# A macaron block with relative-position attention on one core: GpSimd's and the prologue's steps in another order, and the third FFN pass's last steps put between others in the tail

## The chip, the cores and the metric

The kernel runs on one core of a Trainium2 chip. The metric is the device time of one execution in microseconds (us), the median of several runs. Five instruction streams run side by side and meet only at semaphores: TensorE (PE; its weight loads are shown as PEld), VectorE (DVE), ScalarE (ACT), GpSimd (POOL) and SyncE (SP), which here issues nearly all DMAs.

## The reference

```
x = x + 0.5 * ffn(layernorm(x))            # x: 2 batches of 1024 rows, 128 channels, float32
x = x + attention(layernorm(x))            # 16 heads of 8 channels, 4 key/value groups
x = x + 0.5 * ffn(layernorm(x))

attention: scores = q @ k.T + bias         # bias[q, k] = q . E[clip(k - q, -127, 127) + 127]
           softmax over the 1024 keys, times v, then Wo
ffn:       s = x @ Win + bin               # 64 channels m
           h[m, j] = relu(s[m] * W1[m, j] + b1[m, j])        # j = 0..15
           g[m] = sum_j h[m, j] * W2[m, j] + b2[m];  out = g @ Wout + bout
```

## The kernel before, in words

**Passes.** Each FFN runs once per batch, as passes r = 0 and 1 (first FFN), 2 and 3 (second FFN). The 16 hidden units j of a pass are shared out: TensorE sums some of them through diagonal weights (L1201) from relus that ScalarE makes (L798); VectorE sums the others (`hidden_sum`, L984), of which four come from ScalarE and the rest it makes itself by two steps (L969, L972). `g_total` (L992) adds both sums and `widen` (L1210) multiplies with Wout; `residual` (L1001) adds the result to x.

**Attention.** The 32 (batch, head) pairs are 16 units u of two heads. A unit has 8 row blocks of 128 queries, so there are 128 "slots" n; a slot of the main loop computes one block of transposed scores of four tiles (L1308 and L1317, then ScalarE's exponentials, L857) and the product of the block before with v (`weigh`, L1331). The same slot n also looks ahead: `scores` (L1291) of slot n + 11, whose maxima VectorE takes (L1071 for the near tiles, which have a bias, L1074 for the far ones), and `qe` (L1272) of block n + 27, the products of queries with the position table, which ScalarE copies to `qe_stage` (L850).

**The way of the bias.** For a unit, `store_qe` (L511) writes a quarter of `qe_stage` to DRAM and `load_skewed` (L522) reads it back along shifted rows into `bias`. GpSimd keeps the last column (`keep_last`, L650) and sets both edges of each quarter right (`fix`, four instructions L664, L666, L668, L671). Near scores (L1071) of rows 0 to 3 of a unit need quarters 0 and 1, those of rows 4 to 7 quarters 2 and 3.

**The way of the maxima.** When a unit's 8 blocks are scored, VectorE forms `row_max` (`unit_max`, L1083), GpSimd splits it into three bf16 parts (`max_rests`, L677 to L683), TensorE turns them to rows (`max_to_rows`, L1340), VectorE copies these (L1089) and SP puts them below the queries in `q_set` (L528). For unit v + 1 this lies in slot 8v + 5, three slots before the exponentials of that unit begin.

**Order.** Every engine's program is written out by hand. SP and GpSimd have one loop over v = 0..15 for the units; TensorE, ScalarE and VectorE call `slot(n)` for n from -11. Before the slots, the far scores of unit 0 (`FAR`, 16 tiles) run beside the last steps of pass 1. In slots -11 to -1 also the projections of batch 1 run (`second_batch`, `scale_q`, `shift_k`); ScalarE cuts them into parts (`cut`, L821), GpSimd makes the rests (`rests_of_parts`, L694; `last_parts`, L700), and SP stores them (`store_q(1, i)`, `store_k(1, i)`).

## Time and profile before

| what | value |
|---|---|
| median of 3 runs | 556.95 us (556.83 to 557.96) |
| the profiled execution | 558.27 us, of which the span of its instructions is 556.2 us |
| busy, share of the span | PE 86%, DVE 79%, ACT 70%, POOL 38% |
| DMA | 102.18 MB, 184 GB/s over the span |

The profiled execution is 1.3 us above the median. A busy TensorE is not one at its peak: its instructions overlap, and their time also depends on the clock granted to it. In the rows below, a time in square brackets behind a row is the idle time of the engine just before it and what ended it.

### The profile page before, as it was taken

How to read it: one execution, taken by the hardware profiler on the slowest of the kernel's cores; microseconds unless marked ns; L12 is line 12 of the kernel's file. 1: busy time of each engine (PE TensorE's matmuls, PEld its weight loads, DVE VectorE, ACT ScalarE, POOL GpSimd, SP SyncE). 2: the span in 40 equal slices, each digit the busy share in tenths (PEclk: the TensorE clock that was granted, in tenths of full speed). 3: DMA queues.
4: the chain of work that ended last, by engine and by line, in shares of the span. 5: the costliest groups of instructions: out<-in, count | busy, mean ns of one | idle time of the engine just before them, and what ended most of it. 6: DMA issues, size and time to landing. Idle time of an engine off the chain costs nothing.

```text
span 556.2 us, 12795 instructions
## 1 busy us (share of the span) xinstructions
PE 477.9 (86%) x4656; PEld 244.9 (44%) x4656; DVE 439.1 (79%) x1123; ACT 390.2 (70%) x731; POOL 211.6 (38%) x435
## 2 busy tenths in 40 slices
PE   2984667795999799799979997997999999999566
PEld 1442223352555355445535543554455554443422
DVE  5878584884899699779959995997799899867573
ACT  1863332684899699689959995996899777888043
POOL 5910139774424453333335334433333450120030
PEclk9998556577999899889979997999899999999758
DMA  4007898689949587695959595776859540000011
GB/s 120 1 1 218 246 354 290 205 264 314 285 132 312 169 279 234 193 272 169 312 172 335 155 283 186 244 236 191 276 160 324 175 156 4 4 2 1 0 38 39
DMA packets 82281, 102.18 MB, mean 184 GB/s; under 512 B 4890, under 2 KB 78330, under 8 KB 82218
## 3 DMA queue, kind: packets, MB, share of 16 engines
q1 hardware_dynamic: 81426, 100.86, 58.0%
q8 instruction: 37, 0.61, 0.5%
q10 hardware_dynamic: 792, 0.50, 0.4%
q14 instruction: 26, 0.21, 0.1%
HBM read 61.52 MB, written 39.44 MB: 182 GB/s over the span
## 4 chain that ended last, share of the span: by engine, by line
PE 54%; DMA 15%; DVE 13%; POOL 7%; ACT 5%; issue 4%; SPq 1%; DVEq 0%; ACTq 0%; POOLq 0%
PE ps L1331 15%; DMA bias<-qe_dram 11%; PE ps L1308 9%; PE ps L1317 9%; PE ps L1291 7%; PE ps L1201 4%; DVE far_max L1074 2%; DVE score_copy L1071 2%; POOL bias L668 2%; ACT probs L857 2%; PE ps L1272 2%; DMA qe_dram<-qe_stage 2%; DMA k<-k_rows 2%; POOL bias L664 1%; DVE bias L984 1%
## 5 line engine op out<-in xcount | busy, mean ns | idle before, releaser
L857 ACT ACTIVATE probs<-ps 128x512 f32<-128x512 f32 x512 | 279.2, 614 | 65.5 <-PE ps L1317 64.8
L1074 DVE TENSOR_REDUCE far_max<-ps 128x1 f32<-128x512 f32 x256 | 174.4, 687 | 35.2 <-PE ps L1291 33.7
L1291 PE MATMUL ps<-k,q 48*128 48x512 bf16 (+3 forms) x704 | 192.4, 348 | 10.0 <-DVE far_max L1074 5.3
L1308 PEld LDWEIGHTS ps<-ident,bias 64*128 64x128 f32 x1408 | 127.6, 143 | 121.1 <-ACT probs L857 93.4
L1071 DVE CUSTOM_DVE_ANT_0 score_copy<-ps,bias 128x512 bf16<-128x512 f32 x256 | 166.1, 685 | 14.7 <-PE ps L1291 10.1
L1317 PE MATMUL ps<-q,k 51*128 51x128 bf16 (+3 forms) x896 | 177.1, 296 | 0.0
L1308 PE MATMUL ps<-ident,bias 64*128 64x64 f32 x1408 | 163.2, 237 | 6.6 <-ACT qe_stage L850 5.6
L1331 PE MATMUL ps<-probs,v_all 128*32 128x512 f32 x1024 | 142.0, 628 | 1.8 <-ACT probs L857 1.6
L664 POOL TENSOR_SCALAR_AFFINE_SELECT bias<-bias 128x384 f32<-128x384 f32 (+1 forms) x64 | 37.1, 580 | 172.7 <-DMA bias<-qe_dram 172.7
L850 ACT COPY qe_stage<-ps 128x512 f32<-128x512 f32 x128 | 73.8, 584 | 38.6 <-PE ps L1272 31.6
L1317 PEld LDWEIGHTS ps<-q,k 51*128 51x128 bf16 x896 | 73.8, 102 | 0.0
L1291 PEld LDWEIGHTS ps<-k,q 48*128 48x128 bf16 x704 | 59.0, 96 | 28.8 <-DVE far_max L1074 14.1
L1272 PE MATMUL ps<-e_rows,q 48*128 48x256 bf16 x256 | 54.9, 307 | 10.0 <-DMA q<-q_rows 7.2
L668 POOL TENSOR_TENSOR bias<-bias,q_last 128x512 f32<-128x512 f32 (+1 forms) x64 | 59.8, 934 | 0.0
L671 POOL TENSOR_SCALAR_AFFINE_SELECT bias<-bias 128x512 f32<-128x512 f32 (+1 forms) x64 | 37.1, 580 | 4.7
L619 POOL TENSOR_TENSOR norms<-norms,minus_half 128x4 f32<-128x4 f32 x12 | 12.1, 1025 | 63.6 <-DVE norms L938 63.6
L1201 PE MATMUL ps<-qe_stage,w_diag 128*128 128x512 f32 x64 | 34.6, 689 | 1.9 <-ACT qe_stage L798 1.9
L1331 PEld LDWEIGHTS ps<-probs,v_all 128*32 128x32 f32 x1024 | 20.4, 109 | 32.6 <-ACT qe_stage L850 17.2
L1272 PEld LDWEIGHTS ps<-e_rows,q 48*128 48x128 bf16 x256 | 23.2, 101 | 16.2 <-issue 8.8
L650 POOL COPY q_last<-qe_stage 128x4 f32<-128x4 f32 x64 | 10.6, 189 | 32.4 <-ACT qe_stage L850 32.3
L1201 PEld LDWEIGHTS ps<-qe_stage,w_diag 128*128 128x128 f32 x64 | 13.3, 220 | 20.6 <-issue 19.2
L1177 PE MATMUL ps<-ident,bias 128*128 128x128 f32 x48 | 11.1, 395 | 12.6 <-DVE bias L946 12.6
(102 smaller groups left out, 363.1 us busy)
## 6 DMA issues: line engine op xcount, KB each, us to landing
bias<-qe_dram SPq DMA_DIRECT2D x64, 768.0 KB, 7.0
qe_dram<-qe_stage SPq DMA_DIRECT2D x64, 512.0 KB, 8.7
q<-q_rows SPq DMA_DIRECT2D x32, 192.0 KB, 5.6
k<-k_rows SPq DMA_DIRECT2D x32, 102.0 KB
bias<-in_x SPq DMA_DIRECT2D x2, 512.0 KB, 6.0
out<-bias SPq DMA_DIRECT2D x4, 256.0 KB, 2.5
q_rows<-bias SPq DMA_DIRECT2D x1, 768.0 KB, 3.6
q_rows<-late_rows SPq DMA_DIRECT2D x1, 768.0 KB, 8.5
```

Source lines behind the costliest of these rows:

```text
L664: pool.affine_select(out=left, in_=left, compare_op=ALU.is_ge, fill=0.0, base=-1, pattern=[[0, left.shape[1]], [1, P]], channel_multiplier ...
L668: pool.tensor_tensor(right, right, kept.broadcast_to([P, right.shape[1], P]), ALU.subtract).then_inc(bias_fixing, 1)
L850: act.copy(qe_stage[:, h, qt:qt + 2, :].rearrange("p t w -> p (t w)"), ps[:, from_bank, :]).then_inc(t_freed, 1)
L857: act.activation(probs[:, 4 * (n % 2) + t, :], ps[:, from_bank, :], ACT.Exp).then_inc(t_freed, 1)
L1071: dve.tensor_tensor_reduce(score_copy[:, t, :], ps[:, from_bank, :], bias[:, s, h, qt, :], 1.0, -3.0e38, ALU.add, ALU.max, near_max[:, par ...
L1074: dve.tensor_reduce(far_max[:, par, tile:tile + 1], ps[:, from_bank, :], AX_X, ALU.max).then_inc(s_freed, 1)
L1201: pe.matmul(ps[:, FFN_HIDDEN[r], :], w2_diag[:, j, :], hidden[:, n % 4, :], start=(j == 0), stop=(j == PE_UNITS[r] - 1)).then_inc(h_used, 1)
L1272: last = pe.matmul(ps[:, entry[1], QEW * i:QEW * i + QEW], q_set[rows, s, h, P * (qt + i):P * (qt + i) + P], e_rows[rows, :], start=True, ...
L1291: yield pe.matmul(out, q_set[rows, s, h, P * qt:P * qt + P], keys, start=True, stop=True)
L1308: yield pe.matmul(out_all[:, h, 64 * i:64 * i + 64], bias[rows, s, h, qt, w:w + P], ident[rows, 64 * g:64 * g + 64], is_transpose=True, st ...
L1317: yield pe.matmul(out_all[:, :, 64 * a:64 * b].rearrange("p h (t q) -> p h t q", q=64), k_set[rows, ks, variant, P * kt:P * kt + P], queri ...
L1331: last = pe.matmul(ps[strip:strip + 32, OUT_BANK, :], v_all[:, u // QT, u // 2 % G, kt, :], probs[:, 4 * (n % 2) + t, :], start=(kt == 0), ...
```

## The change

It touches no arithmetic and no instruction's size but one: the first two loads of `k_set` for unit 0 take all 1024 keys at once (two DMAs in place of four). All else is order, engine by engine:

- GpSimd: in the loop `max_rests(v + 1)` stands ahead of `fix(v + 2, 2..3)` for every v (before: only for v = 0). Ahead of the loop `fix(0, ...)` comes before `keep_last(1, ...)`, and `fix(1, 2..3)` after `rests_of_parts()`.
- SP: `load_q(2)` and `load_q(3)` after the stores of unit 1; `store_qe(3, 0)` and `store_qe(3, 1)` between the stores of batch 1's parts.
- The prologue on TensorE, ScalarE and VectorE: `transposes(3)` and its copies ahead of the first slot, the projections of batch 1 one slot at a time, `cut(0)` in slot -3, `place_v(1)` in slot -3.
- The tail: VectorE's last two of the 13 units of pass 2 (`IN_SLOTS` is 11) after its last `normalise` and after the copy of `at_t`; `g_total(2)` between the moments and the normalising of pass 3; `residual(2)` after `hidden_sum(3)`; TensorE's `widen(2)` after `bottleneck(3)`.

```diff
@@ SP @@
             sp.wait_ge(pads_written, 48)
-            load_k(0, 0)
-            load_k(0, 1)
-            load_q(2)
+            for base in (0, HB):
+                sp.dma_start(k_set[base:base + KM, 0, :, :], k_rows[0, :, :, 0, :]).then_inc(k_loaded[0], 16)
             for quarter in range(4):
                 store_qe(0, quarter)
             load_skewed(0, 0)
             load_skewed(0, 1)
-            load_q(3)
             for quarter in range(4):
                 store_qe(1, quarter)
+            load_q(2)
+            load_q(3)
...
             for i in range(3):
+                if i == 1:
+                    store_qe(3, 0)
+                if i == 2:
+                    store_qe(3, 1)
                 sp.wait_ge(*((q_cut_by_act, i + 1) if i < 2 else (q_rest_by_pool, 2)))
                 store_q(1, i)
...
             load_skewed(2, 1)
-            store_qe(3, 0)
@@ GpSimd @@
             rstd_of(3)
             for quarter in range(4):
+                fix(0, quarter)
+            for quarter in range(4):
                 keep_last(1, quarter)
-            for quarter in range(4):
-                fix(0, quarter)
...
-            for quarter in range(4):
+            for quarter in range(2):
                 fix(1, quarter)
             for quarter in range(4):
                 keep_last(2, quarter)
             max_rests(0)
             rests_of_parts()
+            for quarter in range(2, 4):
+                fix(1, quarter)
...
-                if v == 0:
-                    max_rests(1)
+                if v + 1 < UNITS:
+                    max_rests(v + 1)
                 if v + 2 < UNITS:
                     for quarter in range(2, 4):
                         fix(v + 2, quarter)
-                if 0 < v and v + 1 < UNITS:
-                    max_rests(v + 1)
@@ ScalarE @@
-                if n == -S_LEAD + 1:
-                    xn_t_copy(3)
...
-                if n == -S_LEAD + 3:
+                if n == -S_LEAD + 5:
                     shift_k(1)
-                if n == -S_LEAD + 4:
+                if n == -3:
                     cut(0)
@@ VectorE @@
-                    hidden_sum(2)
-                if n == SLOTS:
-                    g_total(2)
+                    hidden_sum(2, range(IN_SLOTS))
...
+            hidden_sum(2, [IN_SLOTS])
             dve.wait_ge(at_in_psum, 2)
...
+            hidden_sum(2, [IN_SLOTS + 1])
...
-            layer_norm(5, x1_of[1])
+            moments(5, x1_of[1])
+            g_total(2)
+            normalised(5, x1_of[1])
             xn_t_copy(5)
+            hidden_sum(3)
             residual(2, xn[0])
-            hidden_sum(3)
             g_total(3)
@@ TensorE @@
-            qe(8)
-            qe(9)
-            for i in range(FAR_FIRST, len(FAR)):
+            for i in range(FAR_FIRST, FAR_NEXT):
                 far(i)
-                if i >= len(FAR) - 6:
-                    qe(i - len(FAR) + Q_FIRST)
+            for j in range(8, Q_FIRST):
+                qe(j)
+            for i in range(FAR_NEXT, len(FAR)):
+                far(i)
+            transposes(3)
...
-            widen(2)
             transposes(5)
             bottleneck(3)
+            widen(2)
```

What moves, on GpSimd, in one pass of the loop (an odd or even v alike): before, the four steps of `max_rests` (`max_part`, `max_rest` from `row_max`) stand behind the eight of the two fixes.

```order
L650 COPY q_last<-qe_stage 128x4 x2
L664 AFFINE_SELECT bias<-bias 128x4x128
L666 MEMSET bias 128x128
L668 TENSOR_TENSOR bias<-bias,q_last 128x3x128
L671 AFFINE_SELECT bias<-bias 128x3x128
L664 AFFINE_SELECT bias<-bias 128x4x128
L666 MEMSET bias 128x128
L668 TENSOR_TENSOR bias<-bias,q_last 128x3x128
L671 AFFINE_SELECT bias<-bias 128x3x128
L677 CAST max_part<-row_max 128x16
L679 TENSOR_TENSOR max_rest<-row_max,max_part 128x16
```

After the change, at the same place of the loop (line numbers there are some 7 higher):

```order
L657 COPY q_last<-qe_stage 128x4 x2
L684 CAST max_part<-row_max 128x16
L686 TENSOR_TENSOR max_rest<-row_max,max_part 128x16
L688 CAST max_part<-max_rest 128x16
L690 TENSOR_TENSOR max_part<-max_rest,max_part 128x16
L671 AFFINE_SELECT bias<-bias 128x4x128
L673 MEMSET bias 128x128
L675 TENSOR_TENSOR bias<-bias,q_last 128x3x128
L678 AFFINE_SELECT bias<-bias 128x3x128
```

The split of the maxima no longer stands behind the fixes, which wait for a load from DRAM; the fixes now stand behind the split, which waits for `row_max`.

SP's queue between the first scores and the loop, before (stores of batch 1's parts to `q_rows` and `k_rows`, then the second half of unit 2's bias, then three quarters of `qe_stage`, of which the first two are unit 3's quarters 0 and 1):

```order
L475 DMA q_rows<-late_rows 128x3x1024
L481 DMA k_rows<-attn 64x3x1024
L475 DMA q_rows<-late_rows 128x2x1024
L481 DMA k_rows<-attn 64x2x1024
L475 DMA q_rows<-late_rows 128x1024
L481 DMA k_rows<-attn 64x1024
L522 DMA bias<-qe_dram 128x4x384 x2
L511 DMA qe_dram<-qe_stage 128x4x256 x3
```

and after:

```order
L477 DMA q_rows<-late_rows 128x3x1024
L483 DMA k_rows<-attn 64x3x1024
L513 DMA qe_dram<-qe_stage 128x4x256
L477 DMA q_rows<-late_rows 128x2x1024
L483 DMA k_rows<-attn 64x2x1024
L513 DMA qe_dram<-qe_stage 128x4x256
L477 DMA q_rows<-late_rows 128x1024
L483 DMA k_rows<-attn 64x1024
L524 DMA bias<-qe_dram 128x4x384 x2
L513 DMA qe_dram<-qe_stage 128x4x256
```

Two of the three stores now stand ahead of the last parts of batch 1, which wait for GpSimd.

VectorE in the tail, before, from its last own hidden unit of pass 2 to the normalising of pass 3 (`o_recip` and `attn` are the last unit's `normalise`):

```order
L969 TENSOR_SCALAR bias<-bias,w_chan 128x512
L972 TENSOR_SCALAR bias<-bias 128x512
L984 SCALAR_TENSOR_TENSOR bias<-bias,w_chan 128x512
L992 SCALAR_TENSOR_TENSOR bias<-ps,w_chan,bias 128x512
L1096 RECIPROCAL o_recip<-ps 128x16
L1109 TENSOR_TENSOR attn<-ps,o_recip 128x2x4x8 x2
L1159 COPY at_t<-ps 128x2x4x64
L1114 TENSOR_TENSOR x<-ps,x 128x512 x2
```

and after:

```order
L1103 RECIPROCAL o_recip<-ps 128x16
L1116 TENSOR_TENSOR attn<-ps,o_recip 128x2x4x8 x2
L976 TENSOR_SCALAR bias<-bias,w_chan 128x512
L979 TENSOR_SCALAR bias<-bias 128x512
L991 SCALAR_TENSOR_TENSOR bias<-bias,w_chan 128x512
L1164 COPY at_t<-ps 128x2x4x64
L976 TENSOR_SCALAR bias<-bias,w_chan 128x512
L979 TENSOR_SCALAR bias<-bias 128x512
L991 SCALAR_TENSOR_TENSOR bias<-bias,w_chan 128x512
L1121 TENSOR_TENSOR x<-ps,x 128x512 x2
```

Six instructions of hidden units that stood ahead of `normalise` now stand behind it, three on each side of the copy of `at_t`.

## Rows read from the trace of the kernel before

**Rows 1.** The page's first line.

```profile
span 556.2 us, 12795 instructions
```

**Rows 2.** Waits of the whole span: us in total, times, longest us.

```profile
PE ps L1340 <- POOL max_part L683: 17.5, 7, 3.7
```

**Rows 3.** Timeline of GpSimd, loop pass v = 6: start us, us, instruction.

```profile
279.77 0.64 POOL L664 TENSOR_SCALAR_AFFINE_SELECT bias<-bias 128x512 f32<-128x512 f32 x1 [7.21 <-DMA bias<-qe_dram]
...
284.02 0.20 POOL L677 CAST max_part<-row_max 128x16 bf16<-128x16 f32 x1
...
284.86 0.22 POOL L683 TENSOR_TENSOR max_part<-max_rest,max_part 128x16 bf16<-128x16 f32 x1
```

**Rows 4.** Timelines of VectorE and of TensorE at the same place.

```profile
280.48 0.17 DVE L1083 TENSOR_TENSOR row_max<-near_max,far_max 128x16 f32<-128x16 f32 x1
...
278.33 1.06 PE L1331 MATMUL ps<-probs,v_all 128*32 128x512 f32 x8
281.05 1.07 PE L1331 MATMUL ps<-probs,v_all 128*32 128x512 f32 x8
285.22 0.27 PE L1340 MATMUL ps<-ident,max_part 128*48 128x128 bf16 x1 [3.11 <-POOL max_part L683]
```

**Rows 5.** Timeline of TensorE: `max_to_rows` of units 1, 2, 6, 8 and 12.

```profile
128.24 0.24 PE L1340 MATMUL ps<-ident,max_part 128*48 128x128 bf16 x1
159.34 0.24 PE L1340 MATMUL ps<-ident,max_part 128*48 128x128 bf16 x1
259.51 0.24 PE L1340 MATMUL ps<-ident,max_part 128*48 128x128 bf16 x1
310.24 0.24 PE L1340 MATMUL ps<-ident,max_part 128*48 128x128 bf16 x1
412.80 0.24 PE L1340 MATMUL ps<-ident,max_part 128*48 128x128 bf16 x1
```

**Rows 6.** Windows: us, busy (instructions) of PE, PEld, DVE, ACT, POOL, PEclk, DMA share, GB/s.

```profile
259.50:281.90 22.40, 22.33 (x277) 11.99 (x273) 20.91 (x54) 20.80 (x42) 6.95 (x16) 1.00 0.86 258
281.90:285.20 3.30, 0.21 (x4) 0.01 (x1) 0.64 (x3) 0.57 (x2) 3.00 (x11) 0.88 0.11 40
285.20:288.50 3.30, 3.28 (x31) 2.29 (x35) 2.26 (x7) 2.01 (x4) 0.14 (x2) 0.50 0.07 14
```

**Rows 7.** Timelines of SP's queue and of ScalarE in loop pass v = 0.

```profile
124.06 1.44 SPq L511 DMA_DIRECT2D qe_dram<-qe_stage  x2
...
133.45 0.59 ACT L850 COPY qe_stage<-ps 128x512 f32<-128x512 f32 x1 [6.74 <-DMA qe_dram<-qe_stage]
```

**Rows 8.** Prologue: one piece of the chain of waits, then GpSimd's and VectorE's timelines.

```profile
55.64 8.41 DMA k<-k_rows
...
81.26 0.53 POOL L664 TENSOR_SCALAR_AFFINE_SELECT bias<-bias 128x384 f32<-128x384 f32 x1
...
86.14 0.69 DVE L1071 CUSTOM_DVE_ANT_0 score_copy<-ps,bias 128x512 bf16<-128x512 f32 x1 [1.63 <-POOL bias L671]
...
104.25 0.18 DVE L1083 TENSOR_TENSOR row_max<-near_max,far_max 128x16 f32<-128x16 f32 x1
```

**Rows 9.** Tail: timelines of TensorE and VectorE, then a window (columns of rows 6).

```profile
515.19 0.60 PE L1348 MATMUL ps<-ident,o_raw 128*128 128x128 f32 x4
...
527.00 1.71 PE L1210 MATMUL ps<-w_chan,bias 64*128 64x128 f32 x16
...
519.91 0.25 DVE L1096 RECIPROCAL o_recip<-ps 128x16 f32<-128x16 f32 x1
530.97 0.86 DVE L946 TENSOR_SCALAR bias<-x,norms 128x128 f32<-128x128 f32 x3 [0.65 <-POOL norms L619]
548.99 0.75 DVE L992 SCALAR_TENSOR_TENSOR late_rows<-ps,w_chan,late_rows 128x512 f32<-128x512 f32 x1 [2.45 <-PE ps L1201]
...
536.50:538.20 1.70, 0.00 (x0) 0.02 (x1) 0.91 (x2) 1.64 (x3) 0.00 (x0) 0.50 0.71 220
538.20:543.50 5.30, 5.29 (x7) 2.15 (x8) 4.23 (x8) 5.30 (x8) 0.00 (x0) 0.50 0.00 0
```

More of the change, by code:

```diff
@@ L74 @@
 SUM_SLOT = RELU_SLOT + len(RELUS)
+IN_SLOTS = len(DVE_ORDER[2]) - 2
 assert sum(RELUS) == len(ACT_ORDER[2]) and SUM_SLOT <= SLOTS
@@ L85 @@
 FAR = tuple((sc, t) for sc in range(QT) for t in (2, 3))
-FAR_FIRST = 6
+FAR_FIRST, FAR_NEXT = 6, 9
 def staged_in(n):
@@ L581, in _ @@
                 if v + 3 < UNITS:
-                    store_qe(v + 3, 1)
+                    if v:
+                        store_qe(v + 3, 1)
                     store_qe(v + 3, 2)
@@ L902, in _ @@
                 stage_qe(j)
+            xn_t_copy(3)
             for n in range(-S_LEAD, SLOTS + 1):
@@ L956, in xn_t_copy, with hidden_sum @@
                 dve.tensor_copy(xn_t[b][:, BANK:T], ps[:, NORM_BANKS[r][1], :]).then_inc(xnt_by_dve, 1)
-            def hidden_sum(r):
+            def hidden_sum(r, some=None):
                 b = r % B
                 dve.wait_ge(s_by_act, r + 1)
-                for i, j in enumerate(DVE_ORDER[r]):
+                for i in some or range(len(DVE_ORDER[r])):
+                    j = DVE_ORDER[r][i]
                     n = dve_units_before(r) + i
@@ L1130, in slot @@
                     unit_max((n + S_LEAD) // QT)
-                if n == -S_LEAD:
-                    xn_t_copy(3)
-                if n == -S_LEAD + 5:
+                if n == -S_LEAD + 8:
                     place_v(1)
@@ L1148, in _ @@
             moments(3, x1_of[1])
-            for sc, t in FAR[FAR_FIRST:FAR_FIRST + 2]:
+            for sc, t in FAR[FAR_FIRST:FAR_NEXT]:
                 score_max(sc, t)
             normalised(3, x1_of[1])
-            for sc, t in FAR[FAR_FIRST + 2:]:
+            for sc, t in FAR[FAR_NEXT:]:
                 score_max(sc, t)
+            xn_t_copy(3)
             for n in range(-S_LEAD, SLOTS + 2):
                 slot(n)
+            hidden_sum(2, [IN_SLOTS])
             dve.wait_ge(at_in_psum, 2)
@@ L1237, in second_batch @@
             def second_batch(n, t):
-                piece = 4 * (n + S_LEAD) + t
-                if piece in (5, 7):
-                    project_q(1, [(piece - 5) // 2])
-                if piece in (9, 11):
-                    project_k(1, [(piece - 9) // 2])
-                if 13 <= piece < 17:
-                    project_v(1, range(2 * (piece - 13), 2 * (piece - 13) + 2))
+                if t != 1:
+                    return
+                if n + S_LEAD in (1, 2):
+                    project_q(1, [n + S_LEAD - 1])
+                if n + S_LEAD in (3, 4):
+                    project_k(1, [n + S_LEAD - 3])
+                if n + S_LEAD in (5, 6):
+                    first = 4 * (n + S_LEAD - 5)
+                    project_v(1, range(first, first + 4))
             pe.wait_ge(ident_ready, 1)
@@ L1283, in scores @@
                 if sc % (2 * QT) == 0 and t == (0 if sc else 2):
-                    pe.wait_ge(k_loaded[ks], 16 * K_LOADS * (u // 2 // KSETS + 1))
+                    pe.wait_ge(k_loaded[ks], 16 * K_LOADS * (u // 2 // KSETS + 1) - (32 if ks == 0 else 0))
                 wait_bank(pe, entry)
@@ L1411, in slot @@
                     second_batch(n, t)
-                if n == -S_LEAD:
-                    transposes(3)
                 if n == -1:
```

## The prediction

> **What bounds the kernel now.** I read the page first (its span is all the time but some 2 us [rows 1]), then the waits, then single engines' timelines where the chain of waits leaves TensorE. Over most of the span no engine waits long: in the unit from 259.5 to 281.9 us TensorE is busy for 22.33 of 22.40 us at the full clock, VectorE for 20.91, ScalarE for 20.80 [rows 6]. There a slot takes 281.05 - 278.33 = 2.72 us from one `weigh` to the next [rows 4], which ScalarE's four exponentials and one copy nearly fill.
>
> What interrupts this is one wait, TensorE's `max_to_rows` for GpSimd: 17.5 us in 7 waits [rows 2]. The place for unit 7 shows why. `row_max` is there at 280.48 and TensorE has issued all it has ahead of `max_to_rows` by 282.1 [rows 4]. GpSimd, however, stands in `fix(8, 2)`, whose load landed only at 279.77, works through both fixes, and starts `max_rests` at 284.02 [rows 3]. TensorE resumes at 285.22 [rows 4], and then at half rate: the granted clock is 0.50 (1.2 GHz) from 285.2 to 288.5, after 3 idle us [rows 6].
>
> **The change part by part.**
>
> *GpSimd's order in the loop.* `max_rests` now goes first. Had it waited for `row_max` alone, it would have ended at 280.48 + 0.2 + (284.86 + 0.22 - 284.02) = 281.7 [rows 3, 4], before TensorE asks at 282.1. So the whole stall goes at this place, and the clock stays up. The price of a unit without a stall is 282.12 - 259.51 = 22.6 us [rows 4, 5]. The ten units from `max_to_rows` at 159.34 to that at 412.80 took 253.5 us [rows 5]; ten times 22.6 is 226.0. **Gain 27.5 us.** Of this 16.7 are the stalls themselves (the 17.5 of [rows 2] less two short waits outside these units or below 0.6 us), and the rest is what the unit after each pays at the lower clock: 310.24 - 285.22 = 25.0 against 22.6 [rows 5]. Bounds: 17 if no clock time came back, 28.5 if the short stall and its trail after 412.8 go as well.
>
> What is now queued behind `max_rests` on GpSimd: both fixes of the second half of unit v + 2. They take 284.02 - 279.77 = 4.25 us [rows 3]. They used to end just before the maxima and now end about 4.3 us after. VectorE needs them four slots after `max_to_rows`, 4 x 2.72 = 10.9 us less the part of the slot already past, say 9.7. Cover 5 us. Where the load lands earlier (odd v) the fixes are held back some 7 us by `row_max`, and they too end 4.3 us after it: same cover. If it is gone, VectorE's near scores wait, then TensorE.
>
> *`store_qe(3, 0)` and `(3, 1)` earlier.* Before, they were issued at 124.06, after the last parts of batch 1, and ScalarE waited 6.74 us for the first of them to land before it could reuse `qe_stage` at 133.45 [rows 7]. The unit from 128.24 to 159.34 took 31.1 us [rows 5], 8.5 over 22.6. Now the first is issued between the stores of parts 0 and 1, over ten us earlier, more than the 6.74 missing. `keep_last(3, 0)`, which the same copy of ScalarE also needs, is not moved and ends shortly before, so I take **8 us**; bounds 6.7 (the bare wait) and 8.5.
>
> *The prologue.* Four pieces, none of them seen alone in this trace. (a) The first far scores waited for k, 8.41 us after the last of four loads [rows 8]; now there are two, and no load of q behind them. Gain 0 to 3.4 us (the time that TensorE stood idle there), taken as 2. (b) GpSimd began `fix(0, 0)` at 81.26, behind the kept columns of unit 1 [rows 8]; now it begins as soon as unit 0's bias has landed, several us earlier, and VectorE's waits for it (the second of them 1.63 [rows 8]) go. In their place VectorE waits for `transposes(3)`, now ahead of the slots: net 2. (c) The cuts of batch 1 leave ScalarE's path in slot -7 and TensorE's work is less broken up, which also raises its clock: 2. (d) `fix(1, 2..3)` stands behind `rests_of_parts` and q of unit 2 is loaded later: 0 to 3 lost, inside (c). Together **6 us**. Bounds: a loss of 3, if (d) comes in full and nothing else does; a gain of 12, if VectorE, which ends unit 0 with `row_max` at 104.25 [rows 8], runs its 16 near tiles of 0.69 us without a pause from where the first would be without GpSimd's wait (86.14 - 1.63 - 0.69 = 83.8, so to 94.9) and slots -3 to 1 gain 2 at the full clock.
>
> *The tail.* TensorE turned the last unit's output from 515.19 to 515.79; VectorE took it at 519.91, after two hidden units and the total [rows 9]. Now it takes it at 515.8: 4.1 earlier. The two units fall into VectorE's waits for TensorE's transposes and projections. `g_total(2)`, 0.75 us (as long as the same instruction at 548.99), fills the 0.65 us in which VectorE waited for GpSimd's power [rows 9]: cost 0.1. `residual(2)`, two instructions of about 0.65, falls into VectorE's 2.45 us wait for TensorE's last hidden sum [rows 9]: no cost unless TensorE speeds up by more than 1.1. `widen(2)`, 1.71 us of TensorE, falls between `bottleneck(3)` and the first relu, where TensorE did nothing for 1.70 us [rows 9]; it costs 0 to 0.2 and keeps TensorE busy ahead of the hidden sum, whose first 5.3 us ran at clock 0.50 [rows 9]. If this shortens to 2 us, ScalarE's relus limit the rest and up to 1.4 us are gained; I take 0.5. **4.5 us**; bounds 3.3 and 5.5.
>
> The Trainium skill, "TensorE: Matmul & The Clock Gate", section "What's actually happening", says that the clock goes up only after TensorE was busy for a while and falls when it was idle, and by it the filled gap would bring the whole 1.4 us, the total 47.
>
> **Sum.** 27.5 + 8 + 6 + 4.5 = 46 us off the profiled execution's 558.27, so 512.3; less the 1.3 us by which that lies above the median, **511 us**. All lower bounds: 17 + 6.7 - 3 + 3.3 = 24 us, a median of 533. All upper: 28.5 + 8.5 + 12 + 5.5 = 54.5, 502.5.
>
> **The rivals.**
>
> *The DMA takes part of it back.* In the unit of [rows 6] the DMA engines moved 258 GB/s at a share of 0.86, and then rested during the stall at 0.11 and 0.07. Without stalls the next unit's traffic follows at once. If the loads and stores, and no longer ScalarE, set the pace, say 24 us a unit, ten units lose 14 us: 525. For it: nearly full shares in the middle of the unit. Against: a rest remains even at 22.6, since the share is below 1, and `load_skewed` has 5 us of cover. 17%.
>
> *The order in the loop does nothing.* `max_rests` needs `row_max`; if that came late too, the stall would stay and only 18 us of the other parts would come: 538. Against: it was there 3.5 us before `max_rests` began [rows 3, 4], in the longest waits by the same pattern. 4%.
>
> *Slower.* GpSimd's fixes, now behind the maxima, come late for VectorE's near scores in every unit. The place is slot 8v + 9. It begins to cost when the second half's load lands more than 5 us later than at 279.77, and it decides against the change when each of 14 units loses 46 / 14 = 3.3 us beyond that cover. At 5 us beyond it, 70 us are lost against 46 gained: 557 + 24 = 581. Against it: nothing in the change makes these loads start later within their slot. 3%.
>
> **How the numbers follow.** My forecast, 503 to 520 us: 67%. Below 503 (more clock, more in the prologue): 8%. Between 520 and 537 (DMA, or several lower bounds together): 18%. 537 to 556: 4%. Slower: 3%. The range 503 to 527 takes in the forecast and the larger part of the DMA case, some 80%. A measurement of this kernel tells 0.2% (1.1 us) from no change; faster than that 95%, within it 2%, slower 3%.
>
> **What the changed kernel's profile would show.** GpSimd's `max_part` starts right after `row_max` in every unit; TensorE's wait for it is gone from the list of waits; the `max_to_rows` are 22.6 us apart with the clock at 1.00; ScalarE has no long wait for `qe_dram`; `row_max` of unit 0 comes at about 98; VectorE's `o_recip` follows TensorE's turn at once. I would be wrong if VectorE's near scores waited for GpSimd's fixes, if ScalarE's copies waited for stores again, or if the distance of `max_to_rows` were 24 us or more.

## The result, and the profile after

The changed kernel takes 513.76 us (median of 4 runs, 511.83 to 516.34), the kernel before beside it on the same chip 557.46 (556.83 to 564.38). The ratio is 0.919, with a 95% interval of 0.911 to 0.928. Forecast were 511.0 us, in a range of 503 to 527. The profiled execution of the changed kernel is its slowest, 516.34 us with a span of 514.5; the sums below are made between this and the 556.2 of [rows 1], so 41.7 us.

The wait of [rows 2] is no longer in the list; 0.30 us of it are left, at unit 15. GpSimd now waits for VectorE in all 16 units, and less for the bias (45.6 us in all, before 172.7). Waits of the whole span (us in total, times, longest us):

```profile
POOL max_part L684 <- DVE row_max L1090: 133.0, 16, 16.3
...
POOL bias L671 <- DMA bias<-qe_dram: 45.6, 25, 3.7
```

The same place as in [rows 3, 4], timelines of GpSimd, VectorE and TensorE:

```profile
263.73 0.20 POOL L684 CAST max_part<-row_max 128x16 bf16<-128x16 f32 x1 [8.69 <-DVE row_max L1090]
264.58 0.22 POOL L690 TENSOR_TENSOR max_part<-max_rest,max_part 128x16 bf16<-128x16 f32 x1
264.75 0.64 POOL L671 TENSOR_SCALAR_AFFINE_SELECT bias<-bias 128x512 f32<-128x512 f32 x1
...
263.49 0.17 DVE L1090 TENSOR_TENSOR row_max<-near_max,far_max 128x16 f32<-128x16 f32 x1
...
265.06 0.24 PE L1351 MATMUL ps<-ident,max_part 128*48 128x128 bf16 x1
```

`max_part` follows `row_max` at once, and TensorE no longer idles ahead of `max_to_rows`. The windows of this unit and of the 3.3 us behind it, against [rows 6] (columns as there), show the clock at its full level (1.00) where it was 0.50, and no gap in the DMA's work ahead of it:

```profile
242.52:265.06 22.54, 22.47 (x278) 12.00 (x274) 21.04 (x54) 20.93 (x42) 10.09 (x25) 1.00 0.88 258
265.06:268.36 3.30, 3.30 (x47) 2.09 (x44) 3.11 (x8) 2.97 (x6) 3.23 (x7) 1.00 0.17 54
```

`max_to_rows` of units 1, 2 and 12, as in [rows 5], and of unit 15:

```profile
129.35 0.24 PE L1351 MATMUL ps<-ident,max_part 128*48 128x128 bf16 x1
152.38 0.24 PE L1351 MATMUL ps<-ident,max_part 128*48 128x128 bf16 x1
377.74 0.24 PE L1351 MATMUL ps<-ident,max_part 128*48 128x128 bf16 x1
446.93 0.22 PE L1351 MATMUL ps<-ident,max_part 128*48 128x128 bf16 x1 [0.30 <-POOL max_part L690]
```

From these the 41.7 us split without a remainder. Before, unit 15's `max_to_rows` was at 482.57.

| stretch | before | after | gained | forecast |
|---|---|---|---|---|
| start to unit 1 (prologue) | 128.24 | 129.35 | -1.1 | 6 |
| unit 1 to 2 (stores) | 31.10 | 23.03 | 8.1 | 8 |
| unit 2 to 12 (loop) | 253.46 | 225.36 | 28.1 | 27.5 |
| unit 12 to 15 | 69.77 | 69.19 | 0.6 | none |
| unit 15 to the end (tail) | 73.63 | 67.57 | 6.1 | 4.5 |

Three things in the prologue were not foreseen. First, the clock: at 30 us, ahead of every moved step, TensorE's `widen(0)` took 3.00 us in this execution and 1.68 in that of before, and all that follows is 2.55 us late. Second, VectorE's normalising of pass 3 took 4.88 us in place of 2.13 while GpSimd, now early, worked at its fixes. Third, ScalarE waited again for a store of `qe_stage`, now of unit 2. Timelines of VectorE, GpSimd and ScalarE:

```profile
76.61 4.88 DVE L952 TENSOR_SCALAR bias<-x,norms 128x128 f32<-128x128 f32 x8
87.09 0.68 DVE L1078 CUSTOM_DVE_ANT_0 score_copy<-ps,bias 128x512 bf16<-128x512 f32 x1
102.29 0.18 DVE L1090 TENSOR_TENSOR row_max<-near_max,far_max 128x16 f32<-128x16 f32 x1
...
76.52 0.53 POOL L671 TENSOR_SCALAR_AFFINE_SELECT bias<-bias 128x384 f32<-128x384 f32 x1
...
105.87 0.59 ACT L857 COPY qe_stage<-ps 128x512 f32<-128x512 f32 x1 [4.55 <-DMA qe_dram<-qe_stage]
```

The tail, as in [rows 9], timelines of VectorE and TensorE:

```profile
480.19 0.26 DVE L1103 RECIPROCAL o_recip<-ps 128x16 f32<-128x16 f32 x1 [0.49 <-PE ps L1359]
507.33 0.75 DVE L999 SCALAR_TENSOR_TENSOR late_rows<-ps,w_chan,late_rows 128x512 f32<-128x512 f32 x1 [1.28 <-PE ps L1209]
...
483.28 2.02 PE L1370 MATMUL ps<-w_row,at_t 128*128 128x128 f32 x16 [1.24 <-DVE at_t L1164]
494.65 3.09 PE L1218 MATMUL ps<-w_chan,bias 64*128 64x128 f32 x16
```

`o_recip` follows TensorE's turn after 0.49 us, and VectorE still has 1.28 us to wait at the end, where it had 2.45.

### The profile page after: what moved, and what is told of

Same layout as the page of the kernel before. It is cut to its first block, busy times and chain, and to the rows that moved or that the text cites. A ratio compares the mean times of both kernels' runs of the same rounds, so it can differ in the third digit from the quotient of the medians.

```text
span 514.5 us, 12793 instructions
## 1 busy us (share of the span) xinstructions
PE 462.7 (90%) x4656; PEld 237.0 (46%) x4656; DVE 438.8 (85%) x1123; ACT 389.3 (76%) x731; POOL 211.1 (41%) x435
## 4 chain that ended last, share of the span: by engine, by line
PE 68%; DVE 14%; DMA 5%; ACT 5%; issue 4%; POOL 1%; SPq 1%; ACTq 0%; DVEq 0%; POOLq 0%
PE ps L1342 22%; PE ps L1319 12%; PE ps L1328 12%; PE ps L1302 7%; PE ps L1209 4%; DVE far_max L1081 3%; ACT probs L864 3%; DVE score_copy L1078 2%; PE ps L1218 2%; PE ps L1359 2%; DMA k<-k_rows 2%; DMA qe_dram<-qe_stage 2%; PE ps L1282 2%; PE ps L1185 2%; DVE bias L991 2%
## 5 line engine op out<-in xcount | busy, mean ns | idle before, releaser
L1302 PE MATMUL ps<-k,q 48*128 48x512 bf16 (+3 forms) x704 | 184.2, 336 | 10.1 <-DVE far_max L1081 5.4
L1319 PEld LDWEIGHTS ps<-ident,bias 64*128 64x128 f32 x1408 | 123.9, 139 | 113.1 <-ACT probs L864 97.6
L1328 PE MATMUL ps<-q,k 51*128 51x128 bf16 (+3 forms) x896 | 173.1, 287 | 0.0
L1319 PE MATMUL ps<-ident,bias 64*128 64x64 f32 x1408 | 161.1, 233 | 3.2 <-DMA q<-max_row 1.2
L1342 PE MATMUL ps<-probs,v_all 128*32 128x512 f32 x1024 | 137.2, 608 | 1.8 <-ACT probs L864 1.6
L1328 PEld LDWEIGHTS ps<-q,k 51*128 51x128 bf16 x896 | 72.3, 99 | 0.0
L1302 PEld LDWEIGHTS ps<-k,q 48*128 48x128 bf16 x704 | 57.4, 94 | 26.8 <-DVE far_max L1081 12.8
L1282 PE MATMUL ps<-e_rows,q 48*128 48x256 bf16 x256 | 50.6, 290 | 8.8 <-DMA q<-q_rows 7.0
L684 POOL CAST max_part<-row_max 128x16 bf16<-128x16 f32 x16 | 3.2, 198 | 133.0 <-DVE row_max L1090 133.0
L671 POOL TENSOR_SCALAR_AFFINE_SELECT bias<-bias 128x384 f32<-128x384 f32 (+1 forms) x64 | 37.1, 580 | 45.9 <-DMA bias<-qe_dram 45.6
L1282 PEld LDWEIGHTS ps<-e_rows,q 48*128 48x128 bf16 x256 | 21.7, 97 | 18.5 <-issue 9.9
L657 POOL COPY q_last<-qe_stage 128x4 f32<-128x4 f32 x64 | 10.3, 188 | 31.1 <-ACT qe_stage L857 31.0
```

Source lines behind the costliest of these rows:

```text
L671: pool.affine_select(out=left, in_=left, compare_op=ALU.is_ge, fill=0.0, base=-1, pattern=[[0, left.shape[1]], [1, P]], channel_multiplier ...
L1282: last = pe.matmul(ps[:, entry[1], QEW * i:QEW * i + QEW], q_set[rows, s, h, P * (qt + i):P * (qt + i) + P], e_rows[rows, :], start=True, ...
L1302: yield pe.matmul(out, q_set[rows, s, h, P * qt:P * qt + P], keys, start=True, stop=True)
L1319: yield pe.matmul(out_all[:, h, 64 * i:64 * i + 64], bias[rows, s, h, qt, w:w + P], ident[rows, 64 * g:64 * g + 64], is_transpose=True, st ...
L1328: yield pe.matmul(out_all[:, :, 64 * a:64 * b].rearrange("p h (t q) -> p h t q", q=64), k_set[rows, ks, variant, P * kt:P * kt + P], queri ...
L1342: last = pe.matmul(ps[strip:strip + 32, OUT_BANK, :], v_all[:, u // QT, u // 2 % G, kt, :], probs[:, 4 * (n % 2) + t, :], start=(kt == 0), ...
```

## The experiments

All were timed in five rounds beside the kernel before. Its medians there were 559.2 to 560.1 us, 2 to 3 us above those shown so far, so kernels of different sets are best compared by their ratios.

**The parts one by one.** Three kernels make one part of the change each in the kernel before; a fourth is the changed kernel with the old prologue.

```diff
 loop_only, GpSimd
-                if v == 0:
-                    max_rests(1)
+                if v + 1 < UNITS:
+                    max_rests(v + 1)
                 if v + 2 < UNITS:
                     for quarter in range(2, 4):
                         fix(v + 2, quarter)
-                if 0 < v and v + 1 < UNITS:
-                    max_rests(v + 1)
```

> The kernel before with one edit: GpSimd's max_rests(v + 1) ahead of fix(v + 2, 2..3) in its loop. Theory (the terms of the sum add up, and between max_to_rows of units 2 and 12 only this part acts): 28 us faster, 529 to 530 us, TensorE's wait for max_part gone, its max_to_rows 22.5 us apart from unit 2 on. Rival (part of the 28.1 us that the trace after shows in those ten units comes from the earlier stores of the bias or from the prologue, because each shifts where loads land): 15 to 22 us faster, 535 to 542 us, with a remaining wait of TensorE for GpSimd or for the DMA.

Measured: 528.13 us, ratio 0.944 (0.940 to 0.948), some 31 us less. From unit 2 to unit 12:

```profile
157.32 0.24 PE L1338 MATMUL ps<-ident,max_part 128*48 128x128 bf16 x1
382.65 0.24 PE L1338 MATMUL ps<-ident,max_part 128*48 128x128 bf16 x1
```

These are 225.3 us, 28.1 less than before and the same as in the changed kernel. The rival is out: this gain needs no other part. Between the two traces some 3.5 us more are gained: 1.4 in unit 1 to 2 (29.7 against 31.1), 1.0 in the tail, and 0.6 each up to unit 1 and from unit 12 to 15. Nothing shows that the edit made those outside the loop.

```diff
 stores_only, SP
             for i in range(3):
+                if i == 1:
+                    store_qe(3, 0)
+                if i == 2:
+                    store_qe(3, 1)
...
             load_skewed(2, 1)
-            store_qe(3, 0)
```

> The kernel before with only SP's two stores store_qe(3, 0) and (3, 1) put between those of batch 1's parts. Theory: ScalarE's wait of 6.7 us for the DMA of qe_dram goes, the unit from max_to_rows of unit 1 to that of unit 2 gets 8 us shorter (31.1 to 23.1), the time 8 us shorter, 549 us. Rival (with GpSimd's old order of the loop the next stall takes it back, since what is late there is set by the loads): 0 to 4 us faster, 553 to 557 us.

Measured: 551.02 us, ratio 0.984 (0.981 to 0.988), 9 us less. Unit 1 to 2 took 22.8 us (127.18 to 149.97), the ten units behind it 253.9 against 253.5. Nothing is taken back.

```diff
 tail_only, VectorE (TensorE's widen(2) behind bottleneck(3) as well)
                 if n == RELU_SLOT:
-                    hidden_sum(2)
-                if n == SLOTS:
-                    g_total(2)
+                    hidden_sum(2, range(IN_SLOTS))
...
-            layer_norm(5, x1_of[1])
+            moments(5, x1_of[1])
+            g_total(2)
+            normalised(5, x1_of[1])
             xn_t_copy(5)
+            hidden_sum(3)
             residual(2, xn[0])
-            hidden_sum(3)
```

> The kernel before with the tail of the changed one alone (two hidden units and the total of pass 2 moved on VectorE, widen(2) behind bottleneck(3) on TensorE, residual(2) behind the hidden units). Theory: from max_to_rows of unit 15 to the end 6 us less, as between the two traces (73.6 to 67.6 us), so 551 us. Rival (1.6 of these 6 us are TensorE's clock, which differs from run to run and not by the change): 4.5 us faster, 552.5 us.

Measured: 553.27 us, ratio 0.990 (0.985 to 0.994), which holds both theories. In its own trace the tail is 6.7 us shorter than before, but the span only 4.3: from unit 2 to unit 15 it took 327.5 us against 323.2, with eight stalls of TensorE for GpSimd in place of seven. The traces of all runs tell more. From `max_to_rows` of unit 15 to the end the old tail took 72.7 to 73.9 us in three traces, the changed one 67.0 to 69.6 in ten, with means of 73.4 and 68.4. So it gives 5.0 us, and the 6.1 of the profiled pair are near its upper end. One cause of the spread is seen in TensorE's projection, here in the kernel fix0_after_norm below, with the window around it (columns as in [rows 6]):

```profile
480.31 3.53 PE L1371 MATMUL ps<-w_row,at_t 128*128 128x128 f32 x16 [1.24 <-DVE at_t L1165]
...
480.30:483.90 3.60, 3.53 (x16) 3.35 (x16) 2.21 (x5) 0.00 (x0) 0.00 (x0) 0.56 0.00 0
```

In eight traces the same 16 instructions took 2.0 us and VectorE's normalising began 42.3 us behind unit 15's `max_to_rows`, in three 3.5 us and 43.8 (48.4 before, where they took 3.57). The granted clock during them was 1.00 in the profiled execution of the changed kernel, 0.56 in fix0_after_norm and 0.54 before. With the projection at its old pace the rows are ready 4.6 us earlier, by the steps that the prediction counts; the other 1.5 are clock.

The fourth kernel takes the prologue's hunks out of the changed kernel, those of SP ahead of the batch 1 stores, of GpSimd ahead of its loop, and of the first slots.

> The changed kernel with the prologue of the kernel before: everything ahead of batch 1's stores as before, only the loop's order, the two stores and the tail as changed. Theory (the new prologue brings nothing, the traces show max_to_rows of unit 1 1.1 us later with it, of which 2.5 us stood already at 46 us, before any moved step, and is clock that varies): 1 to 2 us slower than the changed kernel's 513.8, that is 514 to 516 us. Rival 1 (the prologue loses as much as the profiled execution shows, 1.1 us): 512 to 513 us. Rival 2 (the prologue does bring the predicted 6 us, and the profiled execution was an untypical one): 518 to 520 us.

Measured: 515.14 us, ratio 0.920 (0.917 to 0.924).

**The prologue.** The changed kernel once more:

> The changed kernel itself once more. It tells whether the 2.5 us by which its first 46 us are longer than in every trace with the old prologue (46.1 against 42.9 to 43.6 us to SP's first store of batch 0's parts) belong to one execution's clock or to the kernel. Theory (clock of one execution): the store is issued at 43 to 44 us, and the median is 511 to 513 us, beside 515 us for the kernel with the old prologue. Rival (it belongs to the kernel): 46 us again, and 513 to 515 us.

Measured: 513.75 us, ratio 0.918 (0.914 to 0.923). SP's first store came at 43.27 us: the 2.5 us belong to an execution. In 30 to 40 us TensorE's granted clock was 1.00 here and, on average, 0.66 in the profiled execution shown above. So the new prologue is worth some 1.4 us by the medians, where the intervals overlap. The table compares traces from SP's first store of batch 0's parts (the mark), which takes the early clock out; "u0" is `max_to_rows` of unit 0, and so on.

| kernel | mark | mark to u0 | u0 to u1 | u1 to u2 | mark to u2 | median us |
|---|---|---|---|---|---|---|
| before | 43.57 | 62.1 | 22.5 | 31.1 | 115.8 | 557 to 560 |
| stores_only | 42.95 | 61.9 | 22.4 | 22.8 | 107.0 | 551.0 |
| old_prologue | 43.24 | 61.3 | 23.6 | 22.5 | 107.4 | 515.1 |
| changed, profiled | 46.12 | 57.6 | 25.6 | 23.0 | 106.3 | 513.8 |
| changed_again | 43.27 | 57.0 | 25.5 | 22.8 | 105.2 | 513.8 |
| widen2_first (tail edited) | 43.15 | 57.4 | 27.0 | 22.5 | 106.8 | 514.3 |
| fix0_after_norm | 43.12 | 54.4 | 28.5 | 23.5 | 106.3 | 514.7 |
| cut0_first | 43.60 | 57.5 | 23.7 | 22.5 | 103.8 | 513.1 |
| both | 43.34 | 54.1 | 28.2 | 22.5 | 104.8 | 512.1 |
| stores2_early | 46.08 | 54.4 | 26.0 | 25.0 | 105.4 | 513.1 |
| last_parts_first | 43.24 | 54.3 | 24.1 | 28.1 | 106.4 | 515.7 |

Row by row: the new prologue brings 4 us up to unit 0 and loses 2 to 4 of them in the unit behind it. Up to unit 2 the two kernels with the old prologue and the early stores took 107.0 and 107.4 us, the three executions of the new one 105.2 to 106.8. So it gains about 1 us, and single traces of one prologue differ by 1.6 us, which is as much as most differences in this table.

What stops the gain is seen at ScalarE's first copy that reuses the part of `qe_stage` of which unit 2's store must have landed. Here it is in old_prologue; the changed kernel's is the last row of the prologue's timelines above.

```profile
102.77 0.59 ACT L854 COPY qe_stage<-ps 128x512 f32<-128x512 f32 x1 [0.85 <-DMA qe_dram<-qe_stage]
```

In ten of the fourteen traces, five with the old prologue and five with the new, this copy begins 59.1 to 60.7 us behind the mark. (The other four are cut0_first, both and the two made from both, below, which move it or what it waits for.) With the new prologue SP issues the first of unit 2's four stores only 1 to 3 us earlier (51.1 to 51.9 us behind the mark, against 52.9 to 54.1), and the copy then follows this issue by 7.9 to 8.5 us, where the old prologue's waits for the store end after 6.2 to 6.8. What ScalarE does earlier just lengthens its wait, from 0.4 to 1.5 us to 4.6 to 7.8. Most of the edits below move a gain to a place further down.

```diff
 fix0_after_norm, GpSimd
             rstd_of(3)
+            pool.wait_ge(xn_ready, 4 * QT)
             for quarter in range(4):
                 fix(0, quarter)
```

> The changed kernel with one wait more: GpSimd begins fix(0, ...) only when VectorE has normalised pass 3. Theory (VectorE's eight 128x128 instructions took 4.9 us in place of 2.1 because GpSimd worked on SBUF beside them, and they stand on the path): they take 2.1 to 2.2 us, the first near scores come 2.7 us earlier relative to the start of the normalising (7.8 in place of 10.5 us), and the time is 1 to 3 us shorter than the changed kernel's. Rival 1 (contention it is not; GpSimd merely starts later): 4.9 us stay and the time is the same or up to 2 us longer. Rival 2 (the time gained there is lost again to SP's queue and ScalarE's wait for the store of unit 2): 2.1 us, but no change of the total within 1 us.

Measured: 514.67 us, ratio 0.921 (0.916 to 0.925). VectorE's, GpSimd's and ScalarE's timelines:

```profile
73.85 2.13 DVE L953 TENSOR_SCALAR bias<-x,norms 128x128 f32<-128x128 f32 x8
81.58 0.68 DVE L1079 CUSTOM_DVE_ANT_0 score_copy<-ps,bias 128x512 bf16<-128x512 f32 x1
...
76.05 0.53 POOL L671 TENSOR_SCALAR_AFFINE_SELECT bias<-bias 128x384 f32<-128x384 f32 x1 [2.26 <-DVE bias L953]
...
102.82 0.59 ACT L858 COPY qe_stage<-ps 128x512 f32<-128x512 f32 x1 [7.83 <-DMA qe_dram<-qe_stage]
```

The normalising takes 2.13 us again, and the near scores begin 7.7 us behind its start in place of 10.5. So the slowdown came from GpSimd's work beside it: it is 4.86 to 4.88 us in all five traces with the fixes beside it and 2.13 in the nine others. But rival 2 holds for the total: ScalarE's wait for the store grew from 4.55 to 7.83 us, and the copy comes at 102.8, where changed_again has it at 102.35.

```diff
 cut0_first, ScalarE
             def slot(n):
+                if n == -3:
+                    cut(0)
                 for j in staged_in(n):
                     stage_qe(j)
...
-                if n == -3:
-                    cut(0)
```

> The changed kernel with ScalarE's cut(0), two casts of 1.05 us, ahead of the two copies to qe_stage in slot -3 and not behind them. Theory (ScalarE waits 4.55 us in that slot for the first store of unit 2's qe_stage, which takes about 8 us from issue to landing, and the casts do not need it): the wait shrinks to 2.5 us, GpSimd's rests and ScalarE's cut(1) come earlier, max_to_rows of unit 1 comes 2 to 3.5 us earlier after that of unit 0 (22.5 to 23.6 in place of 25.6 us), and the time falls by 2 to 3 us. Rival (slots 0 to 5 are bound by TensorE's and VectorE's work, so that the wait is hidden): 25.6 us stay, no change of the total.

Measured: 513.09 us, ratio 0.917 (0.912 to 0.922). Unit 0 to 1 falls to 23.7 us, as the theory said, and unit 2 comes 1.4 to 3.0 us earlier than with the same prologue in the table. But the median falls by 0.7 in place of 2 to 3, which is inside the spread. The tail of this trace is one of the three long ones.

> The changed kernel with both edits, GpSimd's wait ahead of fix(0, ...) and ScalarE's cut(0) first in slot -3. Theory: the gains add, 3 to 5.5 us shorter than the changed kernel's median, 508 to 510.5 us. Rival (SP's queue, which issues without a pause from 78 to 103 us there, brings the stores of unit 2 no earlier, so the first gain turns into a longer wait of ScalarE): only the gain of the second edit, 2 to 3 us.

Measured: 512.05 us (511.37 to 513.13), ratio 0.916 (0.912 to 0.920). The first gain turned into a longer wait (u0 to u1 28.2), as the rival said. It is the lowest median of all, 1.7 us below changed_again in the same set, though the two intervals overlap.

```diff
 stores2_early, SP (on top of both)
             load_q(2)
-            load_q(3)
...
             load_skewed(1, 1)
-            load_k(1, 0)
-            load_k(1, 1)
-            load_q(4)
+            load_q(3)
             for quarter in range(4):
                 store_qe(2, quarter)
             max_rows(0)
+            load_k(1, 0)
+            load_k(1, 1)
             sp.wait_ge(x_new, 4)
             load_skewed(2, 0)
+            load_q(4)
```

> The kernel 'both' with SP's queue in another order: the four stores of unit 2's qe_stage stand ahead of the loads of k for group 1 and of q for unit 4 (about 11 us of issuing), and q of unit 3 behind unit 1's bias. Theory (what holds slots -3 to 0 in every variant is that SP issues the first of these stores only at 94.5 us, after those loads, while ScalarE has filled its first two blocks at 90.3): the store is issued at 90.3 to 91 us, ScalarE's copy of block 24 comes at 98 to 99.5 in place of 102.9 us, the first exponentials of slot 0 at 104.5 to 106 in place of 109.0, and the time is 3 to 4.5 us shorter than that of both (512.05), 507.5 to 509. Rival 1 (the DMA engines, which moved 350 to 390 GB/s from 55 to 108 us, are the limit, and the order of the same bytes changes little): copy of block 24 at 101 to 103, 0 to 1.5 us. Rival 2 (the later loads make unit 2's scores wait): a new wait of TensorE for k at slot 5 and 1 to 5 us slower.

Measured: 513.10 us, ratio 0.917 (0.913 to 0.921). Up to slot 0 the theory holds: the first exponentials came 61.3 us behind the mark (107.41) in place of 65.7. Then it was lost. ScalarE and TensorE now wait for GpSimd in slots 4 and 5 (rows of ScalarE, GpSimd, TensorE):

```profile
125.32 0.58 ACT L858 COPY qe_stage<-ps 128x512 f32<-128x512 f32 x1 [3.34 <-POOL q_last L657]
...
119.66 2.14 POOL L707 TENSOR_TENSOR late_rows<-bias,late_rows 128x1024 bf16<-128x1024 f32 x1
...
126.47 0.27 PE L1352 MATMUL ps<-ident,max_part 128*48 128x128 bf16 x1 [2.89 <-POOL max_part L690]
```

GpSimd had idled 5.08 us for unit 2's bias, with `last_parts` queued behind the fixes. Neither rival had named this wait. So, on top:

```diff
 last_parts_first, GpSimd
             clear_rest(2, 0)
+            keep_last(3, 0)
+            last_parts()
             for quarter in range(2):
                 fix(2, quarter)
-            last_parts()
...
             clear_rest(2, 1)
-            keep_last(3, 0)
```

> The kernel 'stores2_early' with GpSimd's last_parts() (two subtractions of 2.1 us) and keep_last(3, 0) ahead of fix(2, 0..1). There GpSimd stood idle for 5.1 us until unit 2's bias had landed, then did the fixes, then last_parts, and was so 3.3 us late for row_max of unit 1 and for q_last of unit 3; the 4.4 us gained up to slot 0 were gone by max_to_rows of unit 2. Theory (last_parts fits into those 5.1 idle us): TensorE's 2.9 us wait for max_part of unit 1 and ScalarE's 3.3 us wait for q_last go, the distance of max_to_rows of units 1 and 2 falls from 25.0 to 22.5 to 23 us, that from SP's first store of batch 0's parts to max_to_rows of unit 2 from 105.4 to 101 to 102.5 us, and the time is 3 to 4 us shorter than with stores2_early (513.1), 509 to 510 us. Rival (the next thing is then late, the loads of k for group 1 or of unit 2's bias, which stand at the DMA queues): a wait of TensorE or VectorE for the DMA or for fix(2, 0) of 2 us or more in slots 5 to 9, and 512 to 513 us.

Measured: 515.74 us, ratio 0.923 (0.919 to 0.926), against 0.917 with stores2_early; the intervals just meet, so it is no faster and probably slower. GpSimd's delay went (u1 comes 78.4 us behind the mark in place of 80.4), and TensorE then waited for the next transfer, the row maxima that SP had issued at 122.99:

```profile
131.89 0.27 PE L1320 MATMUL ps<-ident,bias 64*128 64x64 f32 x1 [3.88 <-DMA q<-max_row]
```

The rival, the DMA queues. Windows of this kernel for 110 to 122 and 122 to 132 us (columns as in [rows 6]):

```profile
110.00:122.00 12.00, 12.00 (x153) 6.76 (x151) 10.36 (x25) 10.18 (x20) 7.61 (x15) 0.93 1.03 347
122.00:132.00 10.00, 6.05 (x73) 3.11 (x72) 5.94 (x15) 6.24 (x13) 4.45 (x10) 1.00 1.01 335
```

The DMA engines are fully busy there. From 56 to 132 us their share is 0.88 in old_prologue and in changed_again, and 0.91 in both, stores2_early and last_parts_first, at 287, 291 and 291 to 302 GB/s. This would fit a prologue that is bound by DMA from some 56 us on, in which orders of the same bytes differ only in who waits at the end. It is not shown: a unit of the loop has the same share of 0.88 and is not held up by it, and in 90 to 132 us the share is only 0.80 to 0.82 in the changed kernel's two traces and in old_prologue. What is shown is narrower: in every one of these orders some engine came to wait for a transfer or for a step behind one, and by the median none of the edits paid in full. A kernel that moves fewer bytes there, which would decide it, was not tried.

**Two smaller terms.**

```diff
 widen2_first, TensorE
+            widen(2)
             transposes(5)
             bottleneck(3)
-            widen(2)
```

> The changed kernel with widen(2) where it was, ahead of transposes(5). Theory (the tail gained 6.1 and not 4.5 us because TensorE, with widen(2) between bottleneck(3) and the hidden sum, and without pauses ahead, has its clock up earlier, and because the transposes no longer stand behind widen(2)): normalised rows wait 1 to 1.7 us longer for TensorE's transposes, its clock is 0.50 in the first half of the hidden sum as in the kernel before, and the tail from max_to_rows of unit 15 to the end is 68.5 to 69.2 us in place of 67.6, the time 1 to 1.5 us longer. Rival (VectorE alone sets the tail there and the 6.1 us all come from its order): 67.6 us stay within 0.3.

Measured: 514.33 us, ratio 0.918 (0.915 to 0.922). VectorE waits 2.95 us for the transposes in place of 0.57, and TensorE's hidden sum begins 51.9 us behind unit 15's `max_to_rows` in place of 50.7, 1.1 later. The tail is 69.0 us; the seven traces with the same early projection and the new place of `widen(2)` have 67.0 to 68.4, mean 67.9. So the place is worth about 1.1 us, less than one median can tell. The theory's half on the clock did not hold. These are the first 5.3 us of the hidden sum in widen2_first and, below, in the changed kernel (columns as in [rows 6]):

```profile
496.50:501.80 5.30, 5.30 (x8) 2.23 (x9) 4.24 (x8) 5.30 (x8) 0.00 (x0) 0.66 0.00 0
...
497.70:503.00 5.30, 5.30 (x10) 2.41 (x10) 4.16 (x8) 5.24 (x9) 0.00 (x0) 0.69 0.00 0
```

The granted clock is 0.66 with `widen(2)` at its old place and 0.69 at the new one. What the place gives is the earlier transposes, not the clock.

```diff
 four_k_loads, SP
-            for base in (0, HB):
-                sp.dma_start(k_set[base:base + KM, 0, :, :], k_rows[0, :, :, 0, :]).then_inc(k_loaded[0], 16)
+            load_k(0, 0)
+            load_k(0, 1)
```

> The changed kernel with the four loads of k for unit 0 in place of two. In the traces the far scores begin 10.8 to 11.0 us after SP's first issue of k with four loads and two of q behind them, 9.5 to 9.9 us with two. Theory 1 (the number of loads does it: two issues fewer on SP, 1.5 us): 10.8 to 11.0 us again, and 1 to 1.5 us more in total. 
Measured: 514.46 us, ratio 0.919 (0.915 to 0.924). The far scores begin 10.0 us behind the first issue of k, between the theories; with two loads it was 9.5 to 10.4 over eight traces. Behind the mark they begin after 19.7 us with four loads, after 19.2 to 20.1 (mean 19.6) with two, and after 20.3 to 20.7 (mean 20.6) in the five traces in which four are followed by q of unit 2. Nothing else that leads to the far scores differs, so it is the q load that moved the start, by 1 us, and not the number of loads of k.

## Why the prediction was right, and where it missed

**The loop's order: right.** 28.1 us where 27.5 were forecast, the same alone as with the rest. Units are 22.54 us apart at clock 1.00 (forecast 22.6). The fixes end 4.3 us behind the maxima and no near score waits for them, so the slower rival did not come. Nor did that of the DMA in these units: 258 GB/s at a share of 0.88 fit beside ScalarE's work.

**The two stores: right.** 8.1 us (8.3 alone) where 8 were taken.

**The prologue: mis-sized, 1 to 2 us in place of 6.** By its pieces: (a) forecast 2, measured 1, from q and not from the loads' number. The run agrees (19.7 against 19.2 to 20.1 us). (b) to (c) brought `row_max` of unit 0 to 98.8 us in changed_again, near the 98 that was forecast; without GpSimd's work beside the normalising it would have been 96. What failed is what comes behind: it was taken as certain that an earlier unit 0 is an earlier unit 1. The prediction said "ScalarE has no long wait for `qe_dram`", and named copies that wait for stores again as a sign that it was wrong. This sign came, in the prologue: a wait of 4.55 us, as SP issued the stores of unit 2 only at 97.95, at the end of a queue in which q of units 2 and 3, k of group 1 and q of unit 4 follow each other. With either prologue the copy comes 59.1 to 60.7 us behind the mark, so nearly all that was gained ahead of it was lost at it. The rival "the DMA takes part of it back" was put at the loop, where it did not come; that it holds in the prologue, where the share is 0.85 to 0.93 over 76 us in the fourteen traces, is argued and not shown.

**The tail: right within its bounds on average.** 5.0 us over the traces, 4.5 forecast, bounds 3.3 to 5.5; the profiled pair shows 6.1. `normalise` came 4.1 us earlier, as worked out. `residual(2)` is hidden: VectorE still waits 1.28 us for TensorE. Left out was the projection at the full clock, 1.5 us in eight of eleven traces. That this is the change's doing is likely: it never came in the three traces with the old tail, where TensorE idled 4.90 us for `attn` shortly before the projection (0.83 in the changed kernel). But no run isolates it. `widen(2)` was costed at 1.71 us, its time at the full clock, but took 3.09 at 0.50. It did keep TensorE at work ahead of the hidden sum, and in 497.7 to 503.0 us the granted clock was 0.69 on average, against 0.50 before. The prediction gave this to the filled gap and took 0.5 us for it; widen2_first, with 0.66, does not bear that out, and where the higher clock comes from stays open. The Trainium skill, "TensorE: Matmul & The Clock Gate", section "What's actually happening", states that activity releases the throttle, and the prediction drew 1.4 us from it for the filled gap. The runs do not show this: in widen2_first the gap is not filled, and the clock is much the same.

**The total.** The median is 2.8 us above the forecast. In the profiled pair 41.7 us came of 46: the prologue is 7.1 short, 2.5 of it by the early clock, and the other four stretches are 2.8 over. Of these 2.8, 1.6 lie in the tail, most of it clock that the sum did not hold, and 0.6 behind unit 12, where nothing was forecast. That the total came this near is in that part luck.

## What to carry to other kernels

A step that comes earlier is worth only what the next resource lets through: follow the gained time to the next unit's start, past every queue, before it is counted. Here, with the DMA's share at 0.85 to 0.93 over 76 us, edits of the order alone mostly moved a wait; whether fewer bytes there would have helped was not tried. Where GpSimd is let loose earlier, look at what VectorE does from SBUF at that moment.

## What the runs showed of the hardware

Two kinds of VectorE's float32 instructions from SBUF to SBUF slowed down beside GpSimd here. Eight `TENSOR_SCALAR` of 128x128 took 4.88 us beside the fixes and 2.13 without; `TENSOR_REDUCE` from PSUM beside the same fixes kept its 0.6 to 0.7 us. Another place, in every trace, is the start (VectorE, then GpSimd, kernel after):

```profile
21.93 2.46 DVE L979 TENSOR_SCALAR bias<-bias 128x512 f32<-128x512 f32 x1
24.42 4.45 DVE L991 SCALAR_TENSOR_TENSOR bias<-bias,w_chan 128x512 f32<-128x512 f32 x3
...
21.70 4.91 POOL L631 TENSOR_TENSOR bias<-bias,bout 128x1024 f32<-128x1024 f32 x2
```

The `TENSOR_SCALAR` that takes 0.43 us in the tail took 2.46 here, and ended 0.2 us behind GpSimd's first of the two, of 2.45. The three behind it took 4.45 us, where one takes 0.75 in the tail. This fits the Trainium skill, "SBUF — State Buffer", section "SBUF: two separate sides": VectorE in some of its instructions and GpSimd need the same pair of ports, the one that starts first has it for its whole instruction, and the other stands still.

The clock of the first 46 us is not the same in each execution of one kernel. At 30 to 40 us it was 0.66 on average in two of the fourteen traces (the changed kernel's profiled execution and stores2_early) and 1.00 in the other twelve, and the mark lies at 46.1 us in the two and at 42.9 to 43.6 in the twelve, whose code is the same up to there. A profile of either kind can hide or feign a gain of 2.5 us.
